# Attention and ternary feed-forward on one core: the first raw weight load and one pair of bias-row loads take other places in the DMA queue

**Trace summary.** One profiled execution on the slowest core, in us unless ns is written; L12 is line 12 of the kernel. 1 busy time (PEld: TensorE's weight loads), 2 busy tenths in 40 slices (PEclk: granted clock), 3 DMA queues, 4 the chain that ended last, 5 costly groups with the idle time before them and its releaser, 6 DMA issues. The chain is left out here.

```text
span 1665.3 us, 25066 instructions
## 1 busy us (share of the span) xinstructions
PE 1592.9 (96%) x8524; PEld 986.1 (59%) x8524; DVE 996.5 (60%) x1713; ACT 956.7 (57%) x1873; POOL 663.0 (40%) x682
## 2 busy tenths in 40 slices
PE   5699999999999999999998799999999999999997
PEld 3244444444444444444433588888888888888885
DVE  4588988899888988899895422323232323222232
ACT  1377787877877787877877533433333333333332
POOL 1346544555446544555423132323333232323222
PEclk7699999999999999999999899999999999999999
DMA  6556455653565445654443400101001020201010
GB/s 167 132 135 157 135 145 148 171 151 119 148 159 160 137 141 148 177 130 139 127 112 125 140 1 26 51 26 51 26 20 55 0 76 0 76 0 50 0 51 26
DMA packets 108283, 159.83 MB, mean 96 GB/s; under 512 B 14576, under 2 KB 46064, under 8 KB 108176
## 3 DMA queue, kind: packets, MB, share of 16 engines
q1 hardware_dynamic: 108176, 158.49, 33.9%
HBM read 100.43 MB, written 56.69 MB: 94 GB/s over the span
## 5 line engine op out<-in xcount | busy, mean ns | idle before, releaser
L620 DVE TENSOR_REDUCE neg_max<-ring 128x1 f32<-128x512 f32 x1024 | 647.9, 682 | 114.6 <-PE ring L804 114.4
L517 ACT ACTIVATE probs<-ring 128x512 f32<-128x512 f32 x1024 | 558.9, 594 | 173.3 <-PE ring L777 169.3
L1004 POOL TENSOR_TENSOR ssq<-ssq,sq 128x512 f32<-128x512 f32 x120 | 167.9, 1399 | 451.1 <-ACT sq L1052 451.1
L1080 DVE TENSOR_TENSOR h<-up_ps,silu 128x512 f32<-128x512 f32 x128 | 88.5, 691 | 412.7 <-PE up_ps L1149 344.1
L814 PE MATMUL av_ps<-probs,vx 128*32 128x512 f32 x2048 | 276.1, 611 | 0.2 <-ACT probs L517 0.2
L804 PE MATMUL ring<-qk_even 50*128 50x512 f32 x512 | 203.7, 476 | 29.2 <-ACT qk_f L487 11.3
L1050 ACT ACTIVATE hh<-h 128x512 fp32r<-128x512 f32 x128 | 80.9, 632 | 254.1 <-DVE h L1080 254.1
L804 PE MATMUL ring<-qk_odd 50*128 50x512 f32 x512 | 202.2, 457 | 3.4 <-ACT probs L517 0.7
L1149 PE MATMUL gate_ps<-yh,wgu 128*128 128x512 f32 x512 | 199.3, 389 | 1.2 <-POOL power L993 1.2
L1137 PE MATMUL out_ps<-wp,hh 128*128 128x512 f32 x512 | 200.1, 391 | 0.4 <-DVE hl L1084 0.4
L1137 PE MATMUL out_ps<-wp,hl 128*128 128x512 f32 x512 | 199.3, 389 | 0.0
(11 more groups left out here) (97 smaller groups left out, 2234.9 us busy)
## 6 DMA issues: line engine op xcount, KB each, us to landing
parts_d<-parts SPq DMA_DIRECT2D x120, 256.0 KB
qk_even<-parts_d SPq DMA_DIRECT2D x128, 128.0 KB
qk_odd<-parts_d SPq DMA_DIRECT2D x128, 128.0 KB
xs<-in_x_dram SPq DMA_DIRECT2D x16, 512.0 KB, 3.9
qk_even<-parts_d SPq DMA_DIRECT2D x128, 64.0 KB
wf<-in_L_ffn_w_gate_up_dram SPq DMA_DIRECT2D x32, 256.0 KB, 2.8
qk_odd<-parts_d SPq DMA_DIRECT2D x128, 64.0 KB
y_d<-y_s SPq DMA_DIRECT2D x16, 512.0 KB, 3.7
```

The lines of the kernel that those rows point to most:

```text
L517: act.activation(probs[:, k, 2 * half + odd, :], bank[:, :], ACT.Exp).then_inc(exp_done, 1)
L620: dve.tensor_reduce(out=neg_max[:, par, c:c + 1], in_=bank[:, :], axis=AX.X, op=ALU.max, negate=True).then_inc(max_done, 1)
L1004: pool.tensor_tensor(ssq[:, par, :], ssq[:, par, :], sq[:, f % 2, :], ALU.add).then_inc(ssq_done, 1)
L1080: dve.tensor_tensor(h[:, f % 2, :], up_ps[f % 2][:, :], silu[:, f % 2, :], ALU.mult).then_inc(h_done, 1)
```

**Timings so far.**

- time, median of 3 runs: 1665.11 us (1662.85 to 1669.58)
- profiled execution, its own time: 1667.16 us
- its span: 1665.3 us
- TensorE busy: 1592.9 us (96%)
- VectorE busy: 996.5 us (60%)
- ScalarE busy: 956.7 us (57%)
- GpSimd busy: 663.0 us (40%)

**Task.**

```python
# 16 sequences; the attention runs over 512 positions with 256 channels, 16 heads of 16
Q, K, V = (proj(Wq), proj(Wk), proj(Wv))                       # proj: einsum('oc,bct->bto'), split in heads
att = jnp.einsum('bhqd,bhkd->bhqk', Q, K) * (1.0 / math.sqrt(Dh)) + b[0]
att = att * m + (1.0 - m) * NEG_INF                            # m: the mask of the keys
y = jnp.einsum('bhqk,bhkd->bhqd', jax.nn.softmax(att, axis=-1), V)
...
wq_gu = ternary_quant(w_gate_up)    # (4096, 512); scale of 64 weights: the mean of abs(w)
gate, up = jnp.split(jnp.einsum('bsd,hd->bsh', x, wq_gu), 2, axis=-1)
hn = rms_norm(jax.nn.silu(gate) * up)
out = x_in + jnp.einsum('bsh,dh->bsd', hn, ternary_quant(w_proj))   # w_proj (512, 2048)
```

**Patch.** The load of the first three raw weight tiles is issued behind the loads of the second x and its mask, at the start, and no more behind the second batch's constant rows. The bias rows of the second group of heads are issued behind the stores of the second half of the first Q and K, and no more ahead of the first group's stacked rows. Nothing else differs.

```diff
@@ sync engine, start
             load_shift(0)
             sp.wait_ge(x_split, CT)
             load_x(1, 1)
+            load_w(0)
@@
             store_first(2, 2)
             sp.wait_ge(bias_stored, 16)
             load_bias(0, 0, 0)
-            load_bias(0, 0, 1)
             sp.wait_ge(first_out[0], 32)
             load_side(0, 0, 0)
             sp.wait_ge(first_out[2], 32)
             load_side(0, 1, 0)
             store_first(1, 3)
             store_first(3, 4)
+            load_bias(0, 0, 1)
             load_side(0, 0, 1)
             load_side(0, 1, 1)
@@
             load_shift(1)
-            load_w(0)
```

**Forecast.** It took a chain from SyncE's list to bound the kernel: late weights hold ScalarE's cast, hence the Q copy TensorE awaits. Terms: -11.3 (wait) + 0.5 (first score) + 1.5 (maxima) - 3.5 (clock), about -13 us: 1652.5 us, range 1645 to 1658.5.

**Outcome.** Change in run time: -0.56%.

| | before | after |
|---|---|---|
| time, median | 1667.30 us (10 runs, 1662.84 to 1670.48) | 1656.72 us (10 runs, 1655.03 to 1662.67) |
| ratio, 95% interval | | 0.9944 [0.993, 0.9958] |
| profiled execution, its own time and span | 1667.16, 1665.3 us | 1660.62, 1658.8 us |

A forecast was written before the change was run, and what follows sets the result against it.

The forecast's parts named there:

- TensorE's wait of 11.3 us for the Q copy goes: Start of kernel: with weights issued near 11 us, TensorE no longer waits for the next batch's first Q tile; -11.3 us.
- the bias move is worth about 1 us at the first scores: TensorE's first score: two bias issues taken out of the way, half of 3.39 us, give about 1 us back.
- the weights ahead of the stored parts cost up to 1.5 us: TensorE's first score: 768 KB travelling ahead of the stores it waits on make it up to 1.5 us later.
- 0.5 us lost: First score: the sum's +0.5 us, for weights ahead of the stores, less what the bias move gives back.
- the rows of maxima become the next limit, at 1 to 2 us: First exp scores: they may wait 1 to 2 us for the first group's maxima, which SyncE can issue near 53 us.
- save 3 us of issue: SyncE's list at 48 us: moving the weight load away saves about 3 us of issue.
- the 1.5 counted: First exp scores: the sum's +1.5 us for their wait for the maxima, expected at 1 to 2 us.
- the clock gives 2 to 5 us back, as the pause is gone: TensorE, at 1.2 GHz as late as 82 us: kept at 2.4 GHz, part of that stretch gives 2 to 5 us.
- the 3.5 counted: TensorE's clock after the pause: the sum's -3.5 us, for a gain expected at 2 to 5 us.
- The strongest way to no gain: Start: the 768 KB delay first stored parts and later loads by about the pause, clock low again; 1666 us; within 0.5%: 0.15.

**Why the prediction was right in its mechanism and a little too high in its size.**

The forecast was 1652.5 us, about 13 us less; by the ratio over all runs it became 9.3 us less. The main cause of the gain: ScalarE's first weight cast stands ahead of the copy that frees a PSUM bank, and it no longer waits for weights that were issued at 47.76 us. With the weight load alone moved the kernel took 1656.77 us (ratio 0.9933 to before), as good as with both parts; with the weights loaded early but the first cast held until about 55 us it took 1665.28 us (0.9992), and TensorE again waited 15.0 us for that copy. So it is the moment at which ScalarE is released, and not the traffic of the 768 KB (the three raw weight tiles).

- **That TensorE's wait of 11.3 us for the Q copy goes** was right: it is 0 after the change. ScalarE's wait of 32.1 us for the weights went with it.
- **That the bias move is worth about 1 us at the first scores** was right in size: with it alone the first score product starts at 28.59 and not at 29.65 us. It isn't worth time by itself (1664.66 us, ratio 0.9987 [0.9968, 1.0006]), since the wait for the Q copy then grew from 11.31 to 12.02 us.
- **That the weights ahead of the stored parts cost up to 1.5 us** was wrong, harmlessly. With the weight load alone moved the first score started at 29.23 us, 0.4 us before the 29.65 of before. Both moves together were put down as 0.5 us lost, and gave 1.23 us (28.42).
- **That the rows of maxima become the next limit, at 1 to 2 us** named the right wait and missed its size: 4.9 us in the profiled execution (2.53 us with the weight load alone moved). The forecast had SyncE save 3 us of issue and begin this one near 53 us; it began at 54.55. From the weights' old place to the end of the next x and its mask, SyncE took 4.15 us before (47.76 to 51.91) and 2.76 us after (47.58 to 50.34), so 1.4 us were saved: with the weights gone from there, the x and mask loads took 1.23 and 1.49 us to issue in place of 0.38 and 0.47. The four small transfers of the maxima then took 4.30 us to issue, and the product that needs them started 3.1 us after that. Putting this one load ahead of the second batch's constant rows brought the first exp score from 61.99 to 56.93 us, without a wait, though 2.8 us of waits for later maxima followed and the time (1654.69 us) can't be told from that of the kernel after. This wait took the largest part of the missed gain: 4.9 us less the 1.5 counted is 3.4 us.
- **That the clock gives 2 to 5 us back, as the pause is gone** was the other mis-sized term. The slow stretch didn't go, it came earlier: from 62 to 77 us the granted clock was 0.50 (1.2 GHz) with TensorE busy for 14.84 of 15 us, as it was 0.56 from 72 to 87 us before. Against that, the clock was at 1.00 between 36 and 42 us, where it had been 0.50, and the second Q projection took from 37.65 to 39.26 us in place of 39.46 to 42.31, 1.24 us less. By the two traces the clock gave about 0.9 us up to the first exp score (2.12 us less 1.22, worked out below) in place of the 3.5 counted, and next to nothing from there to the second batch.

The sum by the two traces, up to the first exp score: the first score starts 1.23 us earlier; from it to the start of the last product before the old wait (45.08 before, 41.73 after) another 2.12 us are saved, nearly all by the clock, as the waits for VectorE in it are 3.0 us in both; the wait of 11.31 us is gone; from there to the point where the exp scores could start, waits left out, it takes 15.36 and not 12.84 us, 2.52 more; and 4.90 us of wait are new. -1.23 - 2.12 - 11.31 + 2.52 + 4.90 = -7.24 us, which is 61.99 - 69.23. The 2.52 us were not in the forecast at all. Of them 1.22 lie in the second K projection, which ran at 2.4 GHz before (from 67.64 to 69.22 us) and at 1.2 GHz after (53.80 to 56.60 us). Another 0.69 us is a wait for VectorE at 42.93 us; before, VectorE had emptied all banks in the pause (it waited 10.90 us itself). And 0.48 us is the last product ahead of the exp scores, which runs alone after the change (56.60 to 57.09 us) and ran beside them before. The products between (43.96 to 53.80 us against 57.93 to 67.64) make the last 0.13.

The stretch up to the second batch gives another 1.9 us, so the trace is 9.1 us ahead there (89.62 against 98.72 us). It isn't the clock, which was granted at 0.77 on average in this stretch before and 0.73 after: TensorE waited 2.26 us for VectorE in it before (the longest 1.20 and 0.75) and 0.45 us after. So the lead of 9.1 us in place of 12.8 is made up of errors both ways, and that the number came near owes something to luck: 3.4 us too little for the maxima, 2.6 for the clock and 1.3 for the other parts of the 2.52; on the other side 1.7 us at the first scores and these 1.9 us, neither of them in the forecast.

The profiled spans differ by 6.5 us only. The 2.6 us were lost at the end of the attention phase. The same product starts at 884.76 us before and at 875.95 us after, 8.8 us ahead; at the last exp score of the phase it is 6.3 us (918.61 against 912.32), and at the first product of the feed-forward phase 6.4 us (949.14 against 942.73). The rows of this stretch, before, after, and with the maxima issued ahead (length, busy time of TensorE, its weight loads, VectorE, ScalarE and GpSimd, then the granted clock, DMA share and GB/s):

```profile
884.76:918.61 33.85, 29.98 (x168) 9.80 (x168) 13.86 (x25) 25.53 (x51) 9.74 (x12) 0.90 0.35 113
```

```profile
875.95:912.32 36.37, 33.03 (x167) 10.59 (x168) 13.85 (x25) 25.74 (x51) 9.73 (x12) 0.81 0.33 105
```

```profile
872.65:906.52 33.87, 30.25 (x167) 9.62 (x167) 13.86 (x25) 25.64 (x51) 9.76 (x12) 0.90 0.36 115
```

The same work took 2.5 us longer where the mean clock was 0.81. With the weight load alone moved it was as after (36.40 us at 0.81); with the bias loads alone moved, and with the first cast held back, as before (33.83 and 33.92 us at 0.90). The kernel with the maxima ahead has no early pause either and lost nothing here, so the missing pause alone doesn't bring the loss. Why two of the six executions had it is left open, and one execution of each kernel can't tell whether the change makes it likelier.

The Trainium skill, page "TensorE: Matmul & The Clock Gate", Part 1, says that the array's clock is either 1.2 GHz, when idle, or 2.4 GHz, when busy. This case's trace agrees on the two levels, but how busy TensorE was didn't tell which of them was granted: the clock stood at 0.50 from 62 to 77 us with TensorE busy for 14.84 of 15 us, and was at 1.00 from 36 to 42 us with TensorE busy for 4.54 of 6. The measurement decides.

The strongest way to no gain was that 768 KB in front would delay all that is behind. It didn't happen: issuing them took 0.91 + 0.43 us against 2.68 + 0.43 us at its old place, and the first scores came no later.

**What to carry to other kernels.**

When an in-order engine does side work in a gap (here the casts of weights for a later phase), ask what critical instruction stands behind it, and load the side work's data before the first such gap, in a stretch where the DMA queue has room. When a wait of 11 us is removed, read in the issue order what arrives next: the next rows were ready 9.3 us before the queue reached them, and 4.9 of the 11.3 us turned into a wait for them. Don't count on the clock to give back what a removed pause seems to have cost, unless a run shows it.

The Trainium skill, page "Trainium Kernel Development and Optimization", Key Constraints, says that DMAs issued by several engines' queues share the same DMA engines, and that issuing from several saves just the issue time. Here issue time is what held the maxima; no run here tried another engine's queue.

**What the runs showed of the hardware that was not expected.**

- A long pause isn't needed for the lower clock. After the change it was granted from about 43 us on, where TensorE's waits since 36 us had been 0.69 us and less, and TensorE was then busy for 12.79 of 15 us (42 to 57 us, mean 0.54). The busiest stretch of the start (62 to 77 us), behind the wait of 4.9 us, ran wholly at 0.50. With the maxima issued ahead and no pause of 5 us, the mean from 57 to 72 us was 0.77:

```profile
57.00:72.00 15.00, 13.40 (x62) 6.09 (x62) 12.23 (x22) 10.01 (x20) 9.17 (x10) 0.77 0.46 154
```

- The same DMA issues took different times by their place: three loads of 256 KB took 1.34 us to issue at 10.88 us and 3.11 us at 47.76 us, behind the stacked and constant rows; four loads of 4 KB took 4.30 us at 54.55 us, behind the stored parts, and 2.78 us at 45.50 us ahead of them. Taking the weights out of the crowded place didn't free the time that their issue had taken there: the loads of the next x and its mask took 2.72 us in place of 0.85.
- The clock's course differs between executions and is worth microseconds. From the first exp score to the second batch the same products took 29.49 us before, at a mean clock of 0.77, and 26.29 us with only the bias loads moved, at 0.87; yet by the medians that move isn't worth anything that can be told.
- After the change and with the weight load alone moved, SyncE's order from 44 us on is the same and the issue of the maxima started at 54.55 and 54.61 us, yet TensorE's wait for them was 4.90 and 2.53 us. Of the 2.37 us between them 1.14 are TensorE's later arrival (58.23 against 57.09 us), and 1.23 the earlier start of the product behind the transfers (60.76 against 61.99 us), with an issue that took 4.07 and not 4.30 us. A forecast of such a wait can miss by 1 us and more on either side of it.
